# A ninth half-batch place in SBUF, scores taken one step earlier, a new order around the last batch, and y 0 and y 7 stored in halves

**Trace summary.** One profiled execution on the slowest core, in us unless ns is written; L12 is line 12 of the kernel. 1 busy time (PEld: TensorE's weight loads), 2 busy tenths in 40 slices (PEclk: granted clock), 3 DMA queues, 4 the chain that ended last, 5 costly groups with the idle time before them and its releaser, 6 DMA issues.

```text
span 228.4 us, 2489 instructions
## 1 busy us (share of the span) xinstructions
PE 206.1 (90%) x1088; PEld 71.9 (31%) x1088; DVE 83.5 (37%) x105; ACT 24.8 (11%) x62; POOL 3.0 (1%) x12
## 2 busy tenths in 40 slices
PE   7499999999999999999999999887849998699770
PEld 2255554333444333323232222221211232132220
DVE  1000000000010000249488494973634484475590
ACT  2000010001100000222120221201200121030100
POOL 0000040000000000000000000000000000000000
PEclk9779999999999999999999999999976999997955
DMA  6999999999999999999999999999999999999897
GB/s 252 430 426 438 415 435 430 430 422 433 430 422 430 428 425 433 428 422 422 422 436 419 433 425 429 422 439 428 428 436 419 429 436 425 430 428 428 372 412 307
DMA packets 7499, 95.65 MB, mean 419 GB/s; under 512 B 833, under 2 KB 833, under 8 KB 833
## 3 DMA queue, kind: packets, MB, share of 16 engines
q1 hardware_dynamic: 4608, 61.95, 64.0%
q10 hardware_dynamic: 2880, 33.56, 34.6%
HBM read 61.95 MB, written 33.55 MB: 418 GB/s over the span
## 4 chain that ended last, share of the span: by engine, by line
PE 55%; DMA 36%; DVE 6%; issue 0%; ACT 0%; SPq 0%
PE y_ps L215 25%; DMA out_y<-xs 18%; DMA xs<-in_x 14%; PE y_ps L207 7%; PE bx_ps L251 6%; DVE xs L451 6%; PE y_ps L297 6%; PE m_ps L282 5%; DMA xs<-in_w_gq 3%; PE y_ps L208 2%; PE m_ps L273 1%; PE bx_ps L258 1%; PE y_ps L227 0%; PE m_ps L264 0%; ACT m_sb L400 0%
## 5 line engine op out<-in xcount | busy, mean ns | idle before, releaser
L451 DVE TENSOR_TENSOR xs<-y_ps,xs 128x1024 f32<-128x1024 f32 x64 | 74.9, 1217 | 45.8 <-PE y_ps L297 45.6
L215 PE MATMUL y_ps<-xs,head_sb 128*128 128x512 f32 x128 | 57.6, 599 | 0.0
L297 PE MATMUL y_ps<-xr,m_sb 16*128 16x512 f32 x256 | 45.9, 684 | 1.9 <-ACT m_sb L400 1.4
L251 PE MATMUL bx_ps<-xs,b_sb 128*32 128x512 f32 x256 | 32.7, 612 | 8.8 <-DMA xs<-in_x 8.8
L215 PEld LDWEIGHTS y_ps<-xs,head_sb 128*128 128x128 f32 x128 | 23.5, 190 | 31.0 <-issue 30.9
L282 PE MATMUL m_ps<-up_sb,g_scaled 128*16 128x512 f32 x256 | 31.2, 621 | 0.0
L297 PEld LDWEIGHTS y_ps<-xr,m_sb 16*128 16x128 f32 x256 | 14.5, 193 | 30.8 <-DVE xs L451 13.2
L207 PE MATMUL y_ps<-xs,head_sb 128*128 128x512 f32 x32 | 18.9, 676 | 3.4 <-DMA xs<-in_w_gq 3.4
L251 PEld LDWEIGHTS bx_ps<-xs,b_sb 128*32 128x32 f32 x256 | 6.8, 110 | 27.2 <-issue 22.1
L282 PEld LDWEIGHTS m_ps<-up_sb,g_scaled 128*16 128x16 f32 x256 | 7.1, 101 | 23.5 <-issue 19.9
L474 DVE COPY p_sb<-y_ps 128x512 f32<-128x512 f32 x2 | 1.4, 691 | 30.2 <-PE y_ps L215 30.2
(11 more groups left out here) (33 smaller groups left out, 37.4 us busy)
## 6 DMA issues: line engine op xcount, KB each, us to landing
xs<-in_x SPq DMA_DIRECT2D x16, 2048.0 KB, 16.5
out_y<-xs ACTq DMA_DIRECT2D x12, 2048.0 KB, 18.1
xs<-in_w_main SPq DMA_DIRECT2D x8, 2048.0 KB, 17.7
out_y<-xs ACTq DMA_DIRECT2D x8, 1024.0 KB, 6.3
xs<-in_w_gq SPq DMA_DIRECT2D x4, 1280.0 KB, 11.8
up_sb<-in_up SPq DMA_DIRECT2D x2, 2048.0 KB, 22.1
head_sb<-in_head SPq DMA_DIRECT2D x1, 1104.5 KB, 5.2
xs<-in_b_tab SPq DMA_DIRECT2D x1, 1024.0 KB, 13.7
```

The lines of the kernel that those rows point to most:

```text
L215: mm = nc.tensor.matmul(y_ps[:, j * S:(j + 1) * S], a_sb[:, n, :], w_ring[:, at, j * S:(j + 1) * S], start=(n == 0), stop=(n == C - 1))
L251: mm = nc.tensor.matmul(bx_ps[at:at + TILE, :], b_sb[:, b, c * R:c * R + TILE], chunks(b, c), start=(c < 4), stop=(c >= C - 4))
L297: mm = nc.tensor.matmul(y_ps[:, bank * S:(bank + 1) * S], m_sb[rows, b % 2, i * P:(i + 1) * P], xr[rows, b % 2, :], start=True, stop=True)
L451: nc.vector.tensor_tensor(at, y_ps[:, pair:pair + 2 * S], at, ALU.add).then_inc(y_added, 1)
```

**Old kernel.**

| what | value |
|---|---|
| time, median of 3 runs | 230.44 us (229.93 to 230.65) |
| time of the profiled execution | 230.2 us |
| its span | 228.4 us |
| PE busy | 206.1 us (90%) |
| DVE busy | 83.5 us (37%) |
| ACT busy | 24.8 us (11%) |
| moved by DMA | 95.65 MB, mean 419 GB/s |
| HBM read, written | 61.95 MB, 33.55 MB |
| chain that ended last, by engine | PE 55%, DMA 36%, DVE 6% |

**Computes.**

```python
def cond(x, A, B, ids):                       # rank 16
    Bx = einsum('bni,bri->bnr', x, B[ids])
    return einsum('bnr,bor->bno', Bx, A[ids])

def ffn(z, W, down, up, keys, Wq):            # z is the output of cond
    base = einsum('bsi,oi->bso', z, W)
    q = einsum('bi,ki->bk', z.mean(axis=1), Wq)
    coeffs = softmax(einsum('bk,ek->be', q, keys) / sqrt(K))   # 8 experts
    h = einsum('bsi,eir->bser', z, down)
    return base + einsum('be,bser,ero->bso', coeffs, h, up)

y = x + ffn(cond(x, A, B, ids), W, down, up, keys, Wq)
```

**Patch.** The places in SBUF become nine halves in a ring instead of eight (four whole batches): half n = 2b + h now waits for the store of half n - 9. The load of half 8 (x 4's first) goes into the new place as soon as the products g and q are finished, ahead of x 2; the weight ring gets different release points (`GQ_FIRST`). The score of a batch is formed from the sum of `xq`, that is from the four unsummed quarters in 128 rows, instead of from `xr` after `add_quarters`, for which `wat` is repeated in the four quadrants and `ka`, `ones` and `sum_wide` get 128 rows. For the last batch the order changes: groups 1 and 2 of y 6's updates come ahead of the wait for x 7's second half, and group 3 behind it. y 0 and y 7 are stored in two pieces of 2 MiB instead of four of 1 MiB.

```diff
-    SLOTS = 4
+    HALVES = 9
-        xs = sb("xs", [P, SLOTS * C * S])
+        xs = sb("xs", [P, HALVES * HC * S])
-        wat = sb("wat", [P, NB * R])
+        wat = sb("wat", [P, NB, P])
-        ka = sb("ka", [R, NB, E])
-        ones = sb("ones", [R, P])
+        ka = sb("ka", [P, NB, E])
+        ones = sb("ones", [P, P])
-        sum_wide = sb("sum_wide", [R, P])
+        sum_wide = sb("sum_wide", [P, P])
-        GQ_FIRST = (0, 4, 10, 16)
+        GQ_FIRST = (0, 0, 4, 10)
-        PIECES = [HQ if b in (0, LAST) else 1 for b in range(NB)]
+        PIECES = [1] * NB
...
             def load_x(b, h):
-                if b >= SLOTS:
-                    sp.wait_ge(stored[b % SLOTS][h], 16 * PIECES[b - SLOTS])
-                sp.dma_start(chunks(b, h * HC, HC), half_in_dram(x, b, h)).then_inc(x_in[b % SLOTS][h], 16)
+                n = b * XH + h
+                if n >= HALVES:
+                    sp.wait_ge(stored[n % HALVES], 16 * PIECES[(n - HALVES) // XH])
+                sp.dma_start(chunks(b, h * HC, HC), half_in_dram(x, b, h)).then_inc(x_in[n % HALVES], 16)
...
             load_x(1, 0)
             load_x(1, 1)
+            sp.wait_ge(gq_used, C)
+            load_x(4, 0)
             for n, b, h in ((4, 2, 0), (6, 2, 1), (5, 3, 0), (7, 3, 1)):
                 sp.wait_ge(w_used, (n + 1) * WN)
                 load_x(b, h)
-            for n in range(SLOTS * XH, NB * XH):
+            for n in range(HALVES, NB * XH):
                 load_x(n // XH, n % XH)
...
                 for b in range(NB):
-                    mm = nc.tensor.matmul(q_ps[0:R, b * E:(b + 1) * E], wat[:, b * R:(b + 1) * R], keys_sb,
+                    mm = nc.tensor.matmul(q_ps[:, b * E:(b + 1) * E], wat[:, b, :], keys_sb,
                                           start=True, stop=True)
...
                 if b + 1 == LAST:
                     bx(LAST, 0)
                     bx(LAST, 1)
-                if b + 1 < NB:
-                    bx(b + 1, 2)
-                    bx(b + 1, 3)
-                updates(b, 1)
-                if b + 1 < NB:
-                    add_quarters(b + 1)
-                updates(b, 2)
-                if b + 1 < NB:
-                    scores(b + 1)
-                if b + 2 < LAST:
-                    bx(b + 2, 0)
-                updates(b, 3)
+                    updates(b, 1)
+                    updates(b, 2)
+                    bx(LAST, 2)
+                    bx(LAST, 3)
+                    updates(b, 3)
+                    add_quarters(LAST)
+                    scores(LAST)
+                else:
+                    if b + 1 < NB:
+                        bx(b + 1, 2)
+                        bx(b + 1, 3)
+                    updates(b, 1)
+                    if b + 1 < NB:
+                        add_quarters(b + 1)
+                        scores(b + 1)
+                    updates(b, 2)
+                    if b + 2 < LAST:
+                        bx(b + 2, 0)
+                    updates(b, 3)
...
             def quarters(b):
                 act.wait_ge(bx_mm, b + 1)
-                nc.scalar.copy(xq[:, :], bx_ps[:, :]).then_inc(xq_done, 1)
+                nc.scalar.activation(xq[:, :], bx_ps[:, :], ACT.Copy,
+                                     accum_out=x_sum[:, :]).then_inc(xq_done, 1)
+                act.wait_ge(xq_done, b + 1)
+                if b == 0:
+                    act.wait_ge(ones_set, 1)
+                nc.scalar.mul(sum_wide[:, :], ones[:, :], x_sum[:, :]).then_inc(wide_done, 1)
 
             def x_rows(b):
                 act.wait_ge(x_mm, b + 1)
-                nc.scalar.activation(xr[:, b % 2, :], bx_ps[:, :], ACT.Copy,
-                                     accum_out=x_sum[:, :]).then_inc(xr_done, 1)
-                act.wait_ge(xr_done, b + 1)
-                nc.scalar.mul(sum_wide[:, :], ones[:, :], x_sum[0:R, :]).then_inc(wide_done, 1)
+                nc.scalar.copy(xr[:, b % 2, :], bx_ps[:, :]).then_inc(xr_done, 1)
...
+            nc.vector.memset(wat[:, :, :], 0.0).then_inc(wat_cleared, 1)
...
-            nc.vector.tensor_copy(wat[:, :], q_ps[:, 0:NB * R]).then_inc(wat_copied, 1)
+            dve.wait_ge(wat_cleared, 1)
+            nc.vector.tensor_copy(wat[:, :, :].rearrange("p b (j t) -> p b j t", t=TILE)[:, :, :, 0:R],
+                                  q_ps[:, 0:NB * R].rearrange("p (b r) -> p b r", b=NB).unsqueeze(2)
+                                  .broadcast_to([P, NB, OJ, R])).then_inc(wat_copied, 1)
...
-                add_update(b, 2, 0)
-                if b + 1 < NB:
-                    score_max(b + 1)
-                add_update(b, 2, 1)
-                if b + 1 < NB:
-                    scale_g(b + 1)
-                add_update(b, 3, 0)
-                add_update(b, 3, 1)
+                if b + 1 == LAST:
+                    add_update(b, 2, 0)
+                    add_update(b, 2, 1)
+                    add_update(b, 3, 0)
+                    score_max(LAST)
+                    add_update(b, 3, 1)
+                    scale_g(LAST)
+                else:
+                    if b + 1 < NB:
+                        score_max(b + 1)
+                    add_update(b, 2, 0)
+                    if b + 1 < NB:
+                        scale_g(b + 1)
+                    add_update(b, 2, 1)
+                    add_update(b, 3, 0)
+                    add_update(b, 3, 1)
```

More of the change, by code:

```diff
@@ L80, in lora_ffn @@
         w_ring = xs[:, 2 * C * S:2 * C * S + RING * O].rearrange("p (n m) -> p n m", n=RING)
-        gq = xs[:, 4 * C * S - C * GW:4 * C * S].rearrange("p (c m) -> p c m", c=C)
+        gq = xs[:, HALVES * HC * S - C * GW:HALVES * HC * S].rearrange("p (c m) -> p c m", c=C)
         W_PLACE = (0, 1, 2, 3, 0, 2, 1, 3)
-        GQ_FIRST = (0, 4, 10, 16)
+        GQ_FIRST = (0, 0, 4, 10)
         W_FIRST = (None, None, None, None, 0, 2, 1, 3)
@@ L95, in lora_ffn @@
         w_in = [sem(f"w_in{n}") for n in range(WP)]
-        x_in = [[sem(f"x_in{i}_{h}") for h in range(XH)] for i in range(SLOTS)]
-        stored = [[sem(f"stored{i}_{h}") for h in range(XH)] for i in range(SLOTS)]
-        PIECES = [HQ if b in (0, LAST) else 1 for b in range(NB)]
+        x_in = [sem(f"x_in{i}") for i in range(HALVES)]
+        stored = [sem(f"stored{i}") for i in range(HALVES)]
+        PIECES = [1] * NB
         b_in = sem("b_in")
@@ L114, in lora_ffn @@
         gt_copied = sem("gt_copied")
+        wat_cleared = sem("wat_cleared")
         wat_copied = sem("wat_copied")
@@ L139, in chunks @@
         def chunks(b, c, n=1):
-            at = (b % SLOTS * C + c) * S
+            at = ((b * XH + c // HC) % HALVES * HC + c % HC) * S
             return xs[:, at:at + n * S]
@@ L192, in _ @@
                 load_x(b, h)
-            for n in range(SLOTS * XH, NB * XH):
+            for n in range(HALVES, NB * XH):
                 load_x(n // XH, n % XH)
-            for i in range(SLOTS):
-                for h in range(XH):
-                    sp.wait_ge(stored[i][h], 16 * (PIECES[i] + PIECES[i + SLOTS]))
+            for i in range(HALVES):
+                sp.wait_ge(stored[i], 16 * sum(PIECES[n // XH] for n in range(i, NB * XH, HALVES)))
         @block.tensor
@@ L247, in bx @@
                 if q % HQ == 0:
-                    pe.wait_ge(x_in[b % SLOTS][q // HQ], (b // SLOTS + 1) * 16)
+                    n = b * XH + q // HQ
+                    pe.wait_ge(x_in[n % HALVES], (n // HALVES + 1) * 16)
                 for c in range(q * XC, (q + 1) * XC):
@@ L379, in store @@
                     act.dma_start(half_in_dram(y, b, h, i * cs, (i + 1) * cs),
-                                 chunks(b, h * HC + i * cs, cs)).then_inc(stored[b % SLOTS][h], 16)
+                                 chunks(b, h * HC + i * cs, cs)).then_inc(stored[(b * XH + h) % HALVES], 16)
             def quarters(b):
                 act.wait_ge(bx_mm, b + 1)
-                nc.scalar.copy(xq[:, :], bx_ps[:, :]).then_inc(xq_done, 1)
+                nc.scalar.activation(xq[:, :], bx_ps[:, :], ACT.Copy,
[4 more added lines that the diff above has]
+                nc.scalar.mul(sum_wide[:, :], ones[:, :], x_sum[:, :]).then_inc(wide_done, 1)
             def x_rows(b):
                 act.wait_ge(x_mm, b + 1)
-                nc.scalar.activation(xr[:, b % 2, :], bx_ps[:, :], ACT.Copy,
-                                     accum_out=x_sum[:, :]).then_inc(xr_done, 1)
-                act.wait_ge(xr_done, b + 1)
-                nc.scalar.mul(sum_wide[:, :], ones[:, :], x_sum[0:R, :]).then_inc(wide_done, 1)
+                nc.scalar.copy(xr[:, b % 2, :], bx_ps[:, :]).then_inc(xr_done, 1)
             def exponentials(b):
@@ L406, in _ @@
             act.wait_ge(ka_mm, 1)
-            nc.scalar.mul(ka[:, :, :].rearrange("r b e -> r (b e)"), q_ps[0:R, 0:NB * E],
+            nc.scalar.mul(ka[:, :, :].rearrange("p b e -> p (b e)"), q_ps[:, 0:NB * E],
                           SCORE_SCALE).then_inc(ka_copied, 1)
             quarters(0)
```

(1 more changed line is left out.)

**Estimate beforehand.** The prediction took transfers at about 428 GB/s to bound the kernel nearly everywhere. Winning 0.95 us from the dips of slices 38 and 39 and perhaps 0.4 from the last slice took 1.3 us off 230.44: 229.1 us, range 228.0 to 230.4.

**After the run.** Run time stayed within half a per cent, down by 0.18%.

| | before | after |
|---|---|---|
| median of the timed runs (22 each) | 230.58 us | 230.14 us |
| lowest | 229.93 us | 229.79 us |
| time of the profiled execution | 230.2 us | 229.79 us |
| its span | 228.4 us | 228.0 us |

The ratio after to before is 0.9982, 95% interval 0.9974 to 0.999: a gain of 0.18%, some 0.4 us, where 1.3 us were forecast. Some executions of the kernel before lie up to 4 us above its median; such disturbed runs are left out of this and all other ratios.

The account below looks back on a forecast made before the run.

Parts of the forecast that it names:

- The transfers bound the kernel, not TensorE: Nearly everywhere: DMA engines at 90% or more from slice 2 to 37, about 428 GB/s, though the chain names TensorE.
- x 7 lands 4.9 us earlier, near 193 us, since loads run one half further ahead: Last batch's load: the ninth place lets loads run 2.1 MB or 4.9 us further ahead, so x 7 lands near 193 us.
- All of y 7 is added near 213 us: Last batch's adds: done near 213 us while stores still queue, so nothing starves and the larger last piece costs nothing.
- The dips of the last slices are time to be won: End of kernel: dips of slices 38 and 39 go (0.95 us), and perhaps 0.4 of the last slice's 1.6 us.
- Earlier stages gain nothing: Stages ahead of the end: no gain, since their transfers are already dense.
- The long end comes from the larger last piece: Follow-up's rival, no chance given: four pieces for y 7 cut the spread to about 0.7 us, end 1 to 1.5 earlier.
- Slower, near 232.5 us, if x 7 comes no earlier and the store queue runs dry: End: y 7's first store waits for four adds, the last carries 2.45 us more; about 232.5 us, chance of slower 0.09.

**Why the forecast of 1.3 us fell short.**

**The main cause of the outcome.** The time is set by the slowest of the 16 DMA engines, and from the last store of y 6 to the end that one was idle in neither kernel. The change filled the idle time of the others. In the profiled executions the engines' last landings came 1.30 us earlier on the mean, the last of them 0.54 us, and the median time fell by 0.4 us (230.58 to 230.14, ratio 0.9982, 0.9974 to 0.999). That one engine alone can set the time was shown by loading one: with 2048 idle instructions more on GpSimd, whose code is fetched in 16 packets of 8 KB, by the landings all on one DMA engine, the kernel took 238.06 us instead of 230.14, though only 0.13 MB were added to 95.65; in its last store 15 engines landed within 0.15 us and the sixteenth 5.9 us behind the first.

**The transfers bound the kernel, not TensorE: right.** With half of the experts' matmuls left out, TensorE was busy for 12.8 us less and the last adds began 6.6 us earlier, and the time was 229.51 us, 0.9968 of before (0.9951 to 0.9984). The chain that ended last gives TensorE 63% in the kernel after; it follows the compute down to the last add and says nothing of the store queue behind it.

**x 7 lands 4.9 us earlier, near 193 us, since loads run one half further ahead: right.** It landed at 192.96 us instead of 197.93.

**All of y 7 is added near 213 us: missed, without harm.** The adds ended at 217.52 us (208.37 + 9.15). x 7 landed 4.97 us earlier and the adds began 5.29 us earlier (213.66 to 208.37), so the new order and the earlier scores together saved 0.3 us. For 213 us they would have had to save some 5, since the adds ended at 222.81 us before (213.66 + 9.15) and 4.9 were to come from x 7. x 7's second half waited for two of y 6's groups until 195.15 us, and then its 16 matmuls took 3.37 us instead of 1.92. The granted clock was 0.55 from 195.0 to 198.5 us, so mostly at 1.2 GHz, where the kernel before had 1.00 from 180 to 200 us; TensorE had been busy for 6.8 of the 8 us before 194, and what let the clock fall was not tried. No time was lost by it, since the slowest engine still wrote y 6 until 217.69 us, 4.7 us after the first store of y 7 was issued at 213.02.

**The dips of the last slices are time to be won: wrong, and this is the step that failed.** Of the 40 slices of the kernel before, the last three moved 372, 412 and 307 GB/s where 428 is usual; the forecast counted the first two of them as 0.95 us to be won and the third as 0.4 us. But 372 and 412 against 428 is the sum over 16 engines. Before, they ended y 6 between 215.25 and 218.06 us. Those that were done waited for y 7; the slowest went straight on, landing a piece every 2.44 to 2.52 us, as much as its rows take (eight of 309 ns). When the wait was taken away the early engines ran ahead and were idle at the very end instead: slices 38 and 39 rose to 425 and 443 GB/s, and the last fell from 307 to 230. What the last three slices lost together went from 2.6 to 2.5 us only. Of the forecast 1.3 us about 0.4 us came, and not all of them from the dips: the slowest engine ended y 6 0.37 us earlier (218.06 to 217.69), and from there to its last landing it gained 0.17 us more (9.89 to 9.72).

**Earlier stages gain nothing: nearly so, as far as is known.** The 0.37 us at y 6's end are from one execution of each kernel, and executions of the same kernel differ by more (229.79 to 230.94 us for the kernel after). So whether a stage ahead of the last batch gained is not shown.

**The long end comes from the larger last piece: a rival that fell.** With y 7 stored in pieces of 1 MiB again the landings of the last piece still spread over 2.54 us, and the kernel took 230.04 us (0.9991 of before, 0.9976 to 1.0006). The spread was there before the last piece: 2.54 us at y 6's last store.

**Slower, near 232.5 us, if x 7 comes no earlier and the store queue runs dry: a case that did not come up.** x 7 came 4.97 us earlier. The sum was also off, since 230.44 and 2.45 us make 232.9. Larger pieces alone on the kernel before, where x 7 landed at 198.20 us, took 230.91 us.

**What the parts did.** Scores and order alone, with eight places and four pieces, gave 1.0002 (0.9989 to 1.0015): nothing. Two pieces for y 0 and y 7 on the kernel before gave 1.0035 (1.001 to 1.006): from 114 to 126 us the transfers fell from 427 to 408 GB/s, and y 7's first store then came too late even for the slowest engine, which was idle for 1.3 us in the profiled run. With the new scores and order but eight places they gave 1.0032 (1.0006 to 1.0058): the end was dense, but the transfers fell to 382 GB/s from 114 to 126 us, where loads wait for y 0's larger stores. With nine places that stretch ran at 426 GB/s, and nine places with small pieces gave 0.9991 (0.9976 to 1.0006). So the ninth place earned back what the larger pieces cost. Of the 0.4 us, some 0.2 us are an estimate for the larger rows: an engine needs 309 ns for 8 KB and 611 for 16 KB, 7 ns less for each 16 KB, over 32 such rows of y 0 and y 7. The rest is smaller than what can be split here.

**Where the lag of an engine comes from is settled only in part.** In the kernel after, at 30 us all engines counted the same transfer within 0.45 us; by the next one, at 36.9 us, one was 1.97 us behind the first, and a fetch of 16 KB of instructions had taken 1.06 us at 33.0 us. At the next fetch, at 70 us, a second one fell back. The later lags build up while loads and stores share the engines; what causes them is open, and which engine lags the trace does not name.

The Trainium skill's page "DMA: Bandwidth & Descriptors" (section "Why a DMA increments its semaphore by 16 and not by 1") says that a transfer runs on up to 16 engines that finish independently and that only the full count means landed. The trace agrees: 16 counts for each transfer, 2.8 us apart at y 6's last store in the kernel before and 2.54 us at the last store of all in the kernel after. Its page "Runtime: NRT & Kernel Launch" (section "Instruction fetch mechanics") calls the cost of crossing a block of instructions "mostly hidden". The trace agrees for TensorE, which was busy in all of the 4 us from 121 to 125 us while 16 KB of instructions were fetched at 122.3 us. It does not agree for the time of this kernel, which is at the limit of its transfers: the run with 16 more fetches took 3.4% longer than the same kernel without them.

**What to carry to other kernels.**

When DMA is busy everywhere, as here, don't add up the dips of the GB/s row: find in the trace when the first and the last of the 16 engines landed a transfer. If the last landings follow each other at the time of the transfer itself, the store queue is already dense for the engine that sets the end, and issuing stores earlier gains next to nothing: here 0.4 us where the dips promised 1.3. Larger store pieces and an additional buffer went together here: the one delays the release of a place, the other pays for it. Larger pieces without the ninth place cost 0.3%, and the ninth place without them, with the new scores and order, gained nothing that can be told from noise (0.9991, 0.9976 to 1.0006).

**What was not expected of the hardware.**

- Instruction fetches are no small thing for one DMA engine: 16 packets of 8 KB for GpSimd moved the slowest engine's last landing from 227.41 to 236.08 us, 0.54 us for each, though a packet's record shows 309 ns (median). Why it is more than the record is open.
- The engines keep their lag from one transfer to the next while stores are queued: in the kernel after the spread was 2.55 us at y 6's last store, 2.55 at y 7's first and 2.54 at its last. Where most engines had to wait for y 7, it shrank: to 0.8 us in the kernel before, and to 0.2 us when that kernel stored y 7 in two pieces.
- Rows of 8 KB and of 16 KB cost an engine 309 and 611 ns: halving the row adds only some 1%.
